# Issuing the stores of transposed hidden units from ScalarE's queue instead of SyncE's

## The edit

SyncE's store_hidden and its three calls go; ScalarE gets the same function, with the same wait and the same four DMAs. It calls it at granule 13 for layer 0 and 24 for layer 1, and for three early units of layer 0 right behind take_hidden.

```diff
+STORE_AT = {"B": 13, "A": 24}
...
-            def store_hidden(kind, i):
-
-                if not exists(kind, i):
-                    return
-                sp.wait_ge(hidden_turned, HIDDEN[kind, i])
-                for pb, dst in enumerate(store_hidden_rows(hidden_dram[kind], block_of(kind, i))):
-                    sp.dma_start(dst, hidden_t[32 * pb:32 * pb + 32, :, :, :]).then_inc(hidden_stored, 16)
...
-                for kind, j in EARLY_EVAC:
-                    if EARLY_EVAC[kind, j][0] == i:
-                        store_hidden(kind, j)
...
-                if ("B", i) not in EARLY_EVAC:
-                    store_hidden("B", i)
...
-                store_hidden("A", i)
...
+            def store_hidden(kind, i):
+
+                if not exists(kind, i):
+                    return
+                act.wait_ge(hidden_turned, HIDDEN[kind, i])
+                for pb, dst in enumerate(store_hidden_rows(hidden_dram[kind], block_of(kind, i))):
+                    act.dma_start(dst, hidden_t[32 * pb:32 * pb + 32, :, :, :]).then_inc(hidden_stored, 16)
...
                         if evac_at(TAKE_AT, kind, j) == (i, o):
                             take_hidden(kind, j)
+                            if (kind, j) in EARLY_EVAC:
+                                store_hidden(kind, j)
+                        if (kind, j) not in EARLY_EVAC and evac_at(STORE_AT, kind, j) == (i, o):
+                            store_hidden(kind, j)
```

## The computation

```python
x = stack([tbl_f[ids[:, f]] for f in range(39)], axis=1)   # [512, 39, 32]
hidden = x
for i in range(3):                                         # W0, W1, W2: 200 units each
    z = einsum('bmd,bnd->bmnd', x, hidden).reshape(B, -1, D)
    cur = relu(einsum('bcd,co->bod', z, Ws[i]) + bs[i][None, :, None])
    if i != 2:
        hidden, direct = cur[:, :100], cur[:, 100:]
    else:
        direct = cur
    finals.append(direct)
h = concatenate([concatenate(finals, 1).sum(-1), dense_ctx], 1)
y = relu(relu(h @ W_top1 + b_top1) @ W_top2 + b_top2) @ W_top3
```

## Baseline

| what | before |
|---|---|
| time, median of 3 (us) | 2738.77 |
| profiled execution, its own time (us) | 2739.09 |
| its span (us) | 2737.3 |
| granted TensorE clock, mean | 0.996 |
| PE busy | 2626.0 us (96%) |
| ACT (ScalarE) busy | 1534.2 us (56%) |
| DVE (VectorE) busy | 1967.9 us (72%) |
| POOL (GpSimd) busy | 2150.8 us (79%) |
| DMA queue q1 (SyncE's), packets' time | 41.0% of 16 engines |
| chain that ended last, PE's share | 91% |

### Its profile

The page is one execution under the profiler, slowest core; times in us unless marked ns, Lnnn a source line. Parts: engine busy times, 40 slices in busy tenths (PEclk is TensorE's granted clock), DMA queues, the critical chain, the costliest instruction groups (busy, mean ns, idle before and its releaser), DMA issues.

```text
span 2737.3 us, 51711 instructions
## 1 busy us (share of the span) xinstructions
PE 2626.0 (96%) x17732; PEld 2607.2 (95%) x17732; DVE 1967.9 (72%) x2729; ACT 1534.2 (56%) x2286; POOL 2150.8 (79%) x1376
## 2 busy tenths in 40 slices
PE   0699999999999999999999999999999999999998
PEld 0689999999999999999999999999999999999996
DVE  3467777777777777777777777777777777777772
ACT  4355555555555555555655555555555555555552
POOL 5588888877888888877888888887877877777771
PEclk9899999999999999999999999999999999999999
DMA  4354444444444444434434444444443444444340
GB/s 158 105 145 124 111 134 121 117 126 131 124 127 126 126 117 129 124 112 126 143 110 134 122 117 128 123 120 119 136 130 116 126 125 110 133 120 117 101 110 23
DMA packets 330961, 331.47 MB, mean 121 GB/s; under 512 B 197154, under 2 KB 222882, under 8 KB 330595
## 3 DMA queue, kind: packets, MB, share of 16 engines
q1 hardware_dynamic: 324559, 325.48, 41.0%
q0 software_dynamic: 4992, 2.57, 0.7%
q10 hardware_dynamic: 1152, 0.13, 0.0%
HBM read 307.07 MB, written 20.97 MB: 120 GB/s over the span
## 4 chain that ended last, share of the span: by engine, by line
PE 91%; POOL 3%; issue 3%; DMA 1%; DVE 1%; ACT 0%; SPq 0%; ACTq 0%; POOLq 0%; DVEq 0%
PE acc_A L813 28%; PE acc_C L813 28%; PE acc_C L815 13%; PE acc_A L815 13%; PE acc_B L813 6%; PE acc_B L815 3%; POOL z_low L475 2%; POOL x_gathered L459 1%; DMA x_shifted<-x_transposed_dram 0%; PE acc_B L840 0%; PE acc_C L835 0%; PE x_spread L835 0%; DVE z_full L687 0%; ACT z_high L528 0%; DMA hidden_repeated<-hidden_dram_B 0%
## 5 line engine op out<-in xcount | busy, mean ns | idle before, releaser
L475 POOL TENSOR_TENSOR z_low<-z_full,z_high 128x768 fp32r<-128x768 f32 (+3 forms) x1216 | 2001.6, 1674 | 516.7 <-ACT z_high L528 511.5
L528 ACT ACTIVATE z_high<-z_full 128x768 fp32r<-128x768 f32 (+3 forms) x1216 | 937.4, 776 | 650.6 <-PE acc_A L815 223.5
L813 PE MATMUL acc_C<-weights,z_high 128*128 128x400 f32 (+1 forms) x3996 | 1179.7, 363 | 18.4 <-DVE pooled L750 10.3
L813 PE MATMUL acc_A<-weights,z_high 128*128 128x400 f32 x3968 | 1169.7, 363 | 7.8 <-POOL z_low L475 6.8
L815 PE MATMUL acc_C<-weights,z_low 128*128 128x200 f32 (+1 forms) x3996 | 1019.4, 255 | 0.0
L815 PE MATMUL acc_A<-weights,z_low 128*128 128x200 f32 x3968 | 1010.4, 255 | 0.0
L708 DVE TENSOR_TENSOR z_full<-x_spread,hidden_repeated 128x768 f32<-128x768 f32 x896 | 824.1, 948 | 203.6 <-issue 178.8
L813 PEld LDWEIGHTS acc_C<-weights,z_high 128*128 128x128 f32 (+1 forms) x3996 | 751.5, 188 | 19.4 <-DVE pooled L750 10.5
L815 PEld LDWEIGHTS acc_C<-weights,z_low 128*128 128x128 f32 (+1 forms) x3996 | 764.5, 191 | 0.0
L815 PEld LDWEIGHTS acc_A<-weights,z_low 128*128 128x128 f32 x3968 | 757.2, 191 | 0.0
L813 PEld LDWEIGHTS acc_A<-weights,z_high 128*128 128x128 f32 x3968 | 744.2, 188 | 10.8 <-ACT z_high L528 6.2
(11 more groups left out here) (79 smaller groups left out, 572.4 us busy)
## 6 DMA issues: line engine op xcount, KB each, us to landing
hidden_repeated<-hidden_dram_B SPq DMA_DIRECT2D x320, 240.0 KB
hidden_repeated<-hidden_dram_A SPq DMA_DIRECT2D x320, 240.0 KB
x_shifted<-x_transposed_dram SPq DMA_DIRECT2D x62, 819.0 KB
x_repeated<-x_transposed_dram SPq DMA_DIRECT2D x128, 360.0 KB
hidden_dram_B<-hidden_transposed SPq DMA_DIRECT2D x256, 32.0 KB
hidden_dram_A<-hidden_transposed SPq DMA_DIRECT2D x256, 32.0 KB
x_repeated<-x_transposed_dram SPq DMA_DIRECT2D x128, 60.0 KB
x_three_times<-x_transposed_dram SPq DMA_DIRECT2D x62, 117.0 KB
```

Of the source, the lines that this page charges most:

```text
L475: pool.tensor_tensor(zl[0:k, s, 0:n, :], full_of(*key)[0:k, 0:n, :], zh[0:k, s, 0:n, :].bitcast(f32), ALU.subtract).then_inc(low_pool, 1)
L528: act.activation(zh[0:k, s, 0:n, :], full_of(*key)[0:k, 0:n, :], ACT.Copy).then_inc(zh_done, 1)
L813: pe.matmul(acc[acc_of(kind, i)][:, e, 0:2 * UNITS], high, weights[0:k_high, w, :], start=(q == 0 and u == 0), stop=False)
```

## On the chip

The kernel needs nearly the same time, 0.19% less.

| what | before | after |
|---|---|---|
| median, 20 runs each (us) | 2740.09 (2736.88 to 2744.23) | 2734.51 (2731.48 to 2737.27) |
| ratio after / before | | 0.9981, 95% interval 0.9975 to 0.9988 |
| profiled execution, its own time (us) | 2739.09 | 2735.52 |
| its span (us) | 2737.3 | 2733.7 |
| granted TensorE clock, mean | 0.996 | 0.994 |

What follows compares the result with a forecast made beforehand. The prediction took TensorE to bound the kernel nearly everywhere. Ordinary blocks lose nothing, blocks with new x and the drain lose 2 us together: 2738.8 + 2 gives 2741 us, range 2735 to 2752.

Steps and rivals of the forecast that it cites:

- TensorE bounds the kernel from 200 to 2650 us: From 200 to 2650 us TensorE waits only 1.5 us for z_low and 1.0 for z_high; shorter SyncE waits bring almost nothing.
- ScalarE's queue is held about 2.6 us a store: On ScalarE's queue, issuing takes 2.6 us a store, 5.2 us in each of 64 blocks, 333 us in all.
- The lead of the z slots: In ordinary blocks, six z slots leave ScalarE six us ahead of TensorE; the 2.6 us fit, so nothing is lost.
- In the few blocks that also take in new x, and in the drain, the kernel loses 2 us together: Blocks taking in new x, plus the drain, were put at a loss of 2 us together.
- Only the fill could give back a few microseconds of late loads: Before 200 us, shorter waits on SyncE's queue could give back a few microseconds of late loads; nothing entered the sum.
- The drain: At the kernel's end, a loss counted within the 2 us shared with the blocks that take in new x.
- the outcome given the highest chance: Whole kernel: time within 0.2% of before, chance 0.60.
- The strongest rival that was on the table: Stall and recovery exceed the lead in every block; each of 64 loses 0.3 us, about 2760 us; slower by over 0.2%: 0.32.

## Looking back

### Why the prediction was wrong

The main cause of the measured 5.6 us: moving the stores takes about 2.6 us of issuing, twice a round, off SyncE's queue, and in the fill (the first 200 us) and in the few rounds that also store new x (x rounds: 12, 13, 28, 29, 44 and 45) this queue was late with the loads of hidden units (hidden_repeated). VectorE's waits for these loads fell from 11.5 to 1.8 us between 60 and 200 us and from 32.7 to 3.2 us between 200 and 2650 us. Four runs show it. With four spare stores of the same size (constant weights to DRAM that nobody reads) put back on SyncE's queue at every old place, the changed kernel took 2747.4 us instead of 2734.5. With them only in ordinary rounds, those outside the fill and away from the x rounds, it kept its whole gain, 2733.0 us, and with them only in the fill and around the x rounds it took 2749.2. With ten DMAs of 128 bytes at every old place, in place of the four, it took 2749.3, so the queue's time counts, not its bytes.

The traces are set side by side by one copy that ScalarE makes in every round, that of layer C's low half. After the change it came 3.2 us earlier at the end of the fill, 6.5 us earlier behind the last x round and 5.1 us earlier in the drain, and the span ended 3.6 us earlier.

- *TensorE bounds the kernel from 200 to 2650 us, where it waits only 2.5 us, so a freer SyncE queue can bring almost nothing there.* Right for ordinary rounds, in which the two traces keep their distance. Wrong for the x rounds: they gave 3.3 us, in three steps near 655, 1300 and 1950 us. The list of waits was no bound on it; 1.5 of its 2.5 us lie in x rounds, while TensorE's weight loads stood idle for 3.0 us around the three steps.
- *ScalarE's queue is held about 2.6 us a store.* Right: 2.7 us for the store of layer 0 that was looked at, with 2.13 us of idle, and 2.95 us for that of layer 1 in the same round, with 2.01 us.
- *The lead of the z slots, some six us, swallows this in ordinary rounds.* Right for 2.7 us: after the change TensorE's list of waits from 200 to 2650 us is empty. The room of over 3 us that this leaves was too generous for some rounds. With ten short DMAs put on ScalarE's queue in the kernel before, 3.5 us a place, the same copy slid from 4.28 us late at 265 us to 6.09 us late at 548 us, in rounds where GpSimd also gathers up to four tables; from 751 to 1196 us, with three gathers a round, it stayed 8.7 us late. What makes the difference was not tried alone. The lead was counted on ScalarE's casts, and VectorE and GpSimd have to catch up too.
- *In the few blocks that also take in new x, and in the drain, the kernel loses 2 us together.* This step failed, in its sign. The prediction rightly placed two of TensorE's three waits in those rounds (0.5 and 1.0 us, for z_low; the third, 1.0 us for z_high, ends the fill), but let ScalarE's delay add to them and did not ask what had made them. It was SyncE's queue: near 640 us 16 x stores hold it for 8.70 us, the loads behind are late, and VectorE waits 4.25 us for hidden_repeated, then GpSimd, then TensorE. With 2.6 us less on the queue before and behind the x stores this wait is gone, and these rounds gave 3.3 us back.
- *Only the fill could give back a few microseconds of late loads.* This was named and then entered in the sum as nothing. It gave 3.2 us in the profiled pair of runs; a second execution of the same fill, in the kernel with spare stores only in ordinary rounds, gave 5.3. The fill of the kernel before was traced once.
- *The drain.* It did lose, 2.9 us, but as it seems by another way. The copy of the low half was 6.48 us ahead before the drain, 5.08 in it, and the span ended 3.6 us ahead. TensorE ran at 1.2 and not 2.4 GHz for about 9 us of the window from 2680 to 2710 us after, 3.6 us before. No run changes the drain alone, so this cause is argued. The loss is not the same in every trace: the kernel with spare stores only in ordinary rounds lost 0.9 us there.

Rewritten, the sum is: fill -3.2, x rounds -3.3, drain +2.9, so -3.6 us in the profiled pair; the medians of 20 runs say -5.6, and the other 2 us are not placed. That the time stayed within 0.2%, the outcome given the highest chance, is in part luck: the terms are some 3 us each, one of them had been taken for a loss and one for nothing, and they partly cancel.

The strongest rival that was on the table, a loss by ScalarE's delay of 0.3 us in every block, about 2760 us, did not come: ordinary rounds lose nothing. But the delay has its price. Put into the kernel before, as four spare stores of the same size on ScalarE's queue at the same places, with the real stores still on SyncE's, it cost 0.41% (2748.7 us). Nearly all of this arose in the fill and the x rounds, so the two delays hit the same weak rounds: from a kernel that has both, taking SyncE's away wins 14 to 16 us, taking ScalarE's away 8 to 11 (ratios to before: 1.0031 and 1.0041 with both, 0.9981 and 1 with one). The change trades the one for the other, and 5.6 us is the difference. How much ScalarE's delay costs when neither queue is loaded was not tried: no run puts the stores on a third queue.

The Trainium skill says in "DMA: Bandwidth & Descriptors", section "Issuing engines are not separate DMA queues", that DMAs of all engines share the same 16 DMA engines and that issuing from several saves only the issuing time of the sequencer. The traces agree: SyncE's queue took 41.0% of the engines' time before, the two queues 37.6% and 3.9% after. The page adds that this time is usually small beside the DMA. Here the gain came from it: ten DMAs of 128 bytes each took it away as fully as four of 32 KB.

### What to carry to other kernels

A DMA moved from one engine's queue to another takes its issuing time along: price it on both queues, and there where either is late, not over the average round. A wait of the bounding engine, however short, should be followed back to its first cause before its sign is guessed; here a look at what VectorE waited for in the x rounds, 4.25 us near 645 us for a load of hidden units, points to SyncE's queue. If an engine's lead hides a stall, find out how much more it would hide: 2.7 us were free in all ordinary rounds, 3.5 us only in some.

### What the runs showed of the hardware

- Issuing costs far from in proportion to bytes: on SyncE's queue a DMA of 128 bytes took 0.25 us (median of each of two sets of 640), one of 32 KB in 128-byte rows 0.61 us, one of 240 KB 0.77 us. Ten short ones held the queue longer than four large ones, 2.91 against 2.59 us.
- ScalarE's queue issues ahead of its engine: the store stands behind a cast in the program, yet its first DMA was issued at 1484.97 us, before that cast began at 1485.11. When the cast ended, 0.94 us of the 2.7 us of issuing had passed; ScalarE's idle time behind it was 2.13 us.
